# Recurrent interaction tower in 16 chunks: the half-empty last tile of layers 1 and 2 holds its one field in both partition halves and is summed by two float32r matmuls

## What was changed

Part 3 of layers 1 and 2 now has three tiles that are rounded and no longer two (SPLIT), and the rounded tiles are the last of a part and no longer the first. The last one, with the single field, is loaded with that same field in both halves, from a third transfer; its weights too stand in both halves. ScalarE rounds it in both halves. In the upper half VectorE then overwrites the rounded product with what rounding lost (`stack`), so that the tile holds high below and low above. TensorE sums the tile with two float32r matmuls, high weights and low weights, both in the late part with the lows, in place of one float32 matmul; GpSimd's subtraction does not cover it (BOTH_LOWS). `h1`, `h2` and `y_sb` now lie in the space of `pair0`, and the staging area of the weights is larger.

```diff
@@ -46,16 +46,18 @@
+
 TK = 20
 GT = 5
 PARTS = TK // GT
-SPLIT = [3, 2, 3, 2]
+SPLIT = [3, 2, 3, 3]
+BOTH_LOWS = [3, 2, 3, 2]
 MAX_SPLIT = max(SPLIT)
 SPLITS = sum(SPLIT)
 WHOLES = TK - SPLITS
-SPLIT_TILES = [(layer, part * GT + at) for layer in (1, 2) for part in range(PARTS) for at in range(SPLIT[part])]
-WHOLE_TILES = [(layer, part * GT + at) for layer in (1, 2) for part in range(PARTS) for at in range(SPLIT[part], GT)]
+SPLIT_TILES = [(layer, (part + 1) * GT - SPLIT[part] + at) for layer in (1, 2) for part in range(PARTS) for at in range(SPLIT[part])]
+WHOLE_TILES = [(layer, part * GT + at) for layer in (1, 2) for part in range(PARTS) for at in range(GT - SPLIT[part])]
 PRODS = 5
 HIGHS = 5
@@ -112,6 +114,15 @@
 def subs_until(n):
     return sum(m <= n for m in SUBS)
+
+
+def is_stacked(n):
+    return GROUPS[n].layer > 0 and GROUPS[n].part == PARTS - 1
+
+
+def stacked_until(n):
+
+    return sum(is_stacked(m) for m in range(n + 1))
 def tiles_in(g):
@@ -168,9 +179,10 @@
         wt1_sb = sb("wt1_sb", [P, 2, H1])
         wt1d_sb = sb("wt1d_sb", [D, H1])
         wt2_sb = sb("wt2_sb", [P, M1, H2])
-        h1 = sb("h1", [P, M1, ROWS])
-        h2 = sb("h2", [P, M2, ROWS])
-        y_sb = sb("y_sb", [1, ROWS])
+
+        h1 = pair0[:, 0, 0:M1, :]
+        h2 = pair0[:, 0, M1:M1 + M2, :]
+        y_sb = pair0[0:1, 1, 0, :]
         bias_sb = small_sb[:, 0:3]
         bt1_sb = small_sb[:, 3:3 + M1]
@@ -179,7 +191,7 @@
         PIECES = 2
-        stage = [xh[:, 2 * PARTS + i].rearrange("p t w -> p (t w)")[:, 0:SPLITS * S]
+        stage = [xh[:, 2 * (PARTS + i):2 * (PARTS + i + 1)].rearrange("p n t w -> p (n t w)")[:, 0:SPLITS * S]
                  .rearrange("p (t s) -> p t s", s=S) for i in range(PIECES)]
         w0_swapped = prod[:, PRODS - 1].rearrange("p t w -> p (t w)")[:, 0:T0 * S].rearrange("p (t s) -> p t s", s=S)
@@ -202,7 +214,6 @@
         s_w0sum = sem("w0_summed")
         s_whigh = sem("w_high_ready")
         s_wlow = sem("w_low_ready")
-        s_wzero = sem("w_whole_zeroed")
         s_gather = [sem(f"looked_up{c}") for c in range(CHUNKS)]
         s_x0 = [sem(f"x0_stored{i}") for i in range(2)]
         s_three = [sem(f"x0_three_loaded{i}") for i in range(2)]
@@ -214,6 +225,7 @@
         s_prod = sem("products_made")
         s_high = sem("highs_made")
         s_low = sem("lows_made")
+        s_stack = sem("stacked_lows_made")
         s_main = sem("groups_summed")
         s_lowsum = sem("lows_summed")
         s_z = [sem(f"z{layer}_read") for layer in range(3)]
@@ -236,8 +248,14 @@
         def xh_slot(c, part):
             return (c * PARTS + part) % SLOTS
-        def xh_loads(c):
-            return 2 * 16 * (c // AHEAD + 1)
+        def halves(part):
+
+            many = GT - (part == PARTS - 1)
+            pieces = [(0, 0, 2 * part * GT, GT), (HALF, 0, (2 * part + 1) * GT, many)]
+            return pieces + [(HALF, many, 2 * part * GT + many, 1)] * (many < GT)
+
+        def xh_loads(c, part):
+            return 16 * len(halves(part)) * (c // AHEAD + 1)
         def z_of(layer, c):
             return (z0, z1, z2[c % 2])[layer][:, 0:W]
@@ -246,15 +264,19 @@
             g = GROUPS[n]
             return prod[0:ROWS0 if g.layer == 0 else P, n % PRODS, 0:tiles_in(g), :]
-        def prod_sub(s):
-            many = SPLIT[GROUPS[SUBS[s]].part]
-            return prod[:, SUBS[s] % PRODS, 0:many, :]
-
-        def high_sub(s):
-            return high[:, s % HIGHS, 0:SPLIT[GROUPS[SUBS[s]].part], :]
+        def prod_sub(s, many):
+            first = GT - SPLIT[GROUPS[SUBS[s]].part]
+            return prod[:, SUBS[s] % PRODS, first:first + many, :]
+
+        def high_sub(s, many):
+            return high[:, s % HIGHS, 0:many, :]
         def low_sub(s):
-            return low[:, s % LOWS, 0:SPLIT[GROUPS[SUBS[s]].part], :]
+            return low[:, s % LOWS, 0:BOTH_LOWS[GROUPS[SUBS[s]].part], :]
+
+        def stacked(s):
+            part = GROUPS[SUBS[s]].part
+            return high[:, s % HIGHS, SPLIT[part] - 1, :]
         def piece(i):
             return slice(i * SPLITS, (i + 1) * SPLITS)
@@ -294,9 +316,9 @@
             def load_xh(c, part):
                 slot = xh_slot(c, part)
-                for lo, field in ((0, 2 * part), (HALF, 2 * part + 1)):
-                    sp.dma_start(xh[lo:lo + HALF, slot],
-                                 bass.AP(x0_rows, x0_at(c, field * GT), [[0, HALF], [1, GT * W]])
+                for lo, t, field, many in halves(part):
+                    sp.dma_start(xh[lo:lo + HALF, slot, t:t + many, :],
+                                 bass.AP(x0_rows, x0_at(c, field), [[0, HALF], [1, many * W]])
                                  ).then_inc(s_xh[slot], 16)
             store_x0(0)
@@ -320,7 +342,7 @@
                     sp.wait_ge(s_prod, INDEX[Group(2, c - AHEAD, part)] + 1)
                     load_xh(c, part)
             sp.wait_ge(s_ya, 1)
-            sp.dma_start(out.rearrange("b o -> o b"), y_sb[:]).then_inc(s_out, 16)
+            sp.dma_start(out.rearrange("b o -> o b"), y_sb).then_inc(s_out, 16)
             sp.wait_ge(s_out, 16)
         @block.gpsimd
@@ -343,7 +365,8 @@
                 if s >= LOWS:
                     pool.wait_ge(s_lowsum, s - LOWS + 1)
-                pool.tensor_tensor(low_sub(s), prod_sub(s), high_sub(s).bitcast(F32), ALU.subtract).then_inc(s_low, 1)
+                many = BOTH_LOWS[GROUPS[SUBS[s]].part]
+                pool.tensor_tensor(low_sub(s), prod_sub(s, many), high_sub(s, many).bitcast(F32), ALU.subtract).then_inc(s_low, 1)
                 if at < N_LOOKUPS and s % (2 * PARTS) < LOOKUPS:
                     look_up(at)
                     at += 1
@@ -355,12 +378,16 @@
             act.wait_ge(s_x0[0], 16 * 3)
             for i in range(PIECES):
-                act.dma_start(stage[i], w12[:, piece(i), :]).then_inc(s_stage[i], 16)
+
+                act.dma_start(stage[i][:, 0:SPLITS - 1], w12[:, i * SPLITS:(i + 1) * SPLITS - 1, :]).then_inc(s_stage[i], 16)
+                for lo in (0, HALF):
+                    act.dma_start(stage[i][lo:lo + HALF, SPLITS - 1:SPLITS],
+                                  w12[0:HALF, (i + 1) * SPLITS - 1:(i + 1) * SPLITS, :]).then_inc(s_stage[i], 16)
             act.dma_start(small_sb[:], small).then_inc(s_small, 16)
             act.dma_start(dense_t[:], dense_t_in).then_inc(s_small, 16)
             act.dma_start(w_whole[:], w12[:, 2 * SPLITS:2 * TK, :]).then_inc(s_whole, 16)
             for i in range(PIECES):
-                act.wait_ge(s_stage[i], 16)
+                act.wait_ge(s_stage[i], 3 * 16)
                 act.activation(w_high[:, piece(i), :], stage[i], ACT.Copy).then_inc(s_whigh, 1)
             act.wait_ge(s_small, 2 * 16)
@@ -412,7 +439,9 @@
                         act.wait_ge(s_main, SUBS[s - HIGHS] + 1)
                         act.wait_ge(s_low, s - HIGHS + 1)
-                    act.activation(high_sub(s), prod_sub(s), ACT.Copy).then_inc(s_high, 1)
+                        if is_stacked(SUBS[s - HIGHS]):
+                            act.wait_ge(s_lowsum, s - HIGHS + 1)
+                    act.activation(high_sub(s, SPLIT[g.part]), prod_sub(s, SPLIT[g.part]), ACT.Copy).then_inc(s_high, 1)
                 for c in range(CHUNKS):
                     if c and n == first_of(0, c) - 3:
                         copy_x0(c)
@@ -430,7 +459,7 @@
                 act.wait_ge(s_h2, m + 1)
                 act.activation(h2[:, m, :], h2_ps[m], ACT.Relu, bias=bt2_sb[:, m:m + 1]).then_inc(s_h2a, 1)
             act.wait_ge(s_y, 1)
-            act.activation(y_sb[:], y_ps, ACT.Copy).then_inc(s_ya, 1)
+            act.activation(y_sb, y_ps, ACT.Copy).then_inc(s_ya, 1)
         @block.vector
         def _(dve):
@@ -444,9 +473,6 @@
                 dve.wait_ge(s_whigh, i + 1)
                 dve.tensor_tensor(w_low[:, piece(i), :], stage[i], w_high[:, piece(i), :].bitcast(F32),
                                   ALU.subtract).then_inc(s_wlow, 1)
-            dve.wait_ge(s_whole, 16)
-            for layer in (1, 2):
-                dve.memset(w_whole[HALF:P, layer * WHOLES - 1, :], 0.0).then_inc(s_wzero, 1)
             dve.wait_ge(s_w0sum, 1)
             def multiply(n):
@@ -462,7 +488,7 @@
                 else:
                     slot = xh_slot(g.chunk, g.part)
                     rows, one = P, xh[:, slot]
-                    dve.wait_ge(s_xh[slot], xh_loads(g.chunk))
+                    dve.wait_ge(s_xh[slot], xh_loads(g.chunk, g.part))
                     dve.wait_ge((None, s_xk1, s_xk2)[g.layer], g.chunk + 1)
                     other = (None, xk1, xk2[g.chunk % 2])[g.layer][:, 0:W]
@@ -471,8 +497,16 @@
                     dve.wait_ge(s_main, n - PRODS + 1)
                     if subs_until(n - PRODS):
                         dve.wait_ge(s_low, subs_until(n - PRODS))
+                    if is_stacked(n - PRODS):
+                        dve.wait_ge(s_stack, stacked_until(n - PRODS))
```

(28 more changed lines are left out.)

## The program it belongs to

```python
x0 = xk = e                      # (2048, 39, 16): 39 looked-up embeddings of 16 numbers
for idx, (W, b) in enumerate(params):          # W: (39, 39, 128), then (39, 64, 128) twice
    z = relu(jnp.einsum('bhd,bkd,hks->bsd', x0, xk, W) + b[None, :, None])
    if idx != 2:
        xk = z[:, :64, :]
        direct.append(z[:, 64:, :])
    else:
        direct.append(z)
z = jnp.sum(jnp.concatenate(direct, axis=1), axis=-1)
h = relu(concat([z, dense_ctx], axis=1) @ W_top1 + b_top1)
y = relu(h @ W_top2 + b_top2) @ W_top3
```

## Baseline

| what | value |
|---|---|
| time, median of 3 runs | 371.67 us (371.13 to 375.89) |
| the profiled execution, its own time | 370.71 us |
| span of its slowest core, and of all cores | 368.9 us (364.8 to 368.9) |
| TensorE, busy share of the span | 88% |
| GpSimd | 75% |
| VectorE | 63% |
| ScalarE | 42% |
| TensorE in the chain that ended last | 81% |

### Its profile

One profiled execution on the slowest core, in us unless ns is written; L12 is line 12 of the kernel. 1 busy time (PEld: TensorE's weight loads), 2 busy tenths in 40 slices (PEclk: granted clock), 3 DMA queues, 4 the chain that ended last, 5 costly groups with the idle time before them and its releaser, 6 DMA issues.

```text
span 368.9 us, 5454 instructions; the slowest of 8 cores (364.8 to 368.9 us)
## 1 busy us (share of the span) xinstructions
PE 323.0 (88%) x1884; PEld 293.7 (80%) x1884; DVE 231.5 (63%) x198; ACT 154.8 (42%) x266; POOL 276.5 (75%) x214
## 2 busy tenths in 40 slices
PE   0006478599999999999999999999999999999997
PEld 0005357499999999999999999999999999999985
DVE  1002263676777868686868686868686886868510
ACT  0021051427272727272727272727272636354313
POOL 2776046756989898989898989898989693939630
PEclk9999579699999999999999999999999999999999
DMA  3169999999999998989799989998989899800000
GB/s 100 13 172 238 231 210 229 234 230 227 229 216 232 209 215 165 226 166 225 144 225 197 220 154 226 189 234 166 223 171 227 169 223 205 189 1 2 1 2 0
DMA packets 36962, 63.99 MB, mean 173 GB/s; under 512 B 22299, under 2 KB 25980, under 8 KB 36806
## 3 DMA queue, kind: packets, MB, share of 16 engines
q1 hardware_dynamic: 33506, 59.49, 73.4%
q10 hardware_dynamic: 868, 3.48, 3.5%
q0 software_dynamic: 2560, 0.66, 3.0%
HBM read 62.58 MB, written 1.03 MB: 172 GB/s over the span
## 4 chain that ended last, share of the span: by engine, by line
PE 81%; DMA 11%; POOL 3%; issue 3%; SPq 1%; ACT 0%; DVE 0%; DVEq 0%
PE z L523 18%; PE z L513 11%; PE z L530 10%; PE z_odd L523 9%; PE z_even L523 9%; PE z_even L530 5%; PE z_odd L530 5%; PE z L542 5%; DMA xh<-x_rows 4%; DMA x_rows<-emb 3%; PE z_even L542 3%; PE z_odd L542 2%; POOL emb L329 2%; DMA emb<-in_table_dram,rows_sb 2%; DMA ids_sb<-in_ids_dram 2%
## 5 line engine op out<-in xcount | busy, mean ns | idle before, releaser
L346 POOL TENSOR_TENSOR low<-prod,high 128x768 fp32r<-128x768 f32 (+1 forms) x128 | 197.0, 1559 | 55.7 <-ACT high L415 54.8
L415 ACT ACTIVATE high<-prod 128x768 fp32r<-128x768 f32 (+1 forms) x128 | 91.2, 734 | 90.8 <-DVE prod L474 90.3
L474 DVE TENSOR_TENSOR prod<-xh,xk 128x1280 f32<-128x1280 f32 x64 | 92.0, 1482 | 35.4 <-ACT xk L368 30.2
L523 PE MATMUL z<-prod,w_whole 128*128 128x256 f32 x320 | 82.6, 390 | 8.4 <-ACT direct L368 5.8
L329 POOL DMA_INDIRECT emb<-in_table_dram,rows_sb x80 | 77.8, 972 | 15.4 <-issue 12.3
L523 PEld LDWEIGHTS z<-prod,w_whole 128*128 128x128 f32 x320 | 57.8, 196 | 14.6 <-ACT direct L368 6.0
L513 PE MATMUL z<-prod,w_sb 117*128 117x256 f32 (+1 forms) x224 | 55.8, 391 | 8.2 <-DVE prod L474 8.2
L474 DVE TENSOR_TENSOR prod<-xh,xk_odd 128x1280 f32<-128x1280 f32 x32 | 46.3, 1484 | 14.7 <-POOL low L346 7.4
L530 PE MATMUL z<-high,w_high 128*128 128x256 f32 x160 | 54.1, 363 | 0.0
L474 DVE TENSOR_TENSOR prod<-xh,xk_even 128x1280 f32<-128x1280 f32 x32 | 46.5, 1485 | 10.6 <-POOL low L346 7.4
L513 PEld LDWEIGHTS z<-prod,w_sb 117*128 117x128 f32 (+1 forms) x224 | 41.9, 197 | 13.6 <-issue 8.6
(11 more groups left out here) (63 smaller groups left out, 332.9 us busy)
## 6 DMA issues: line engine op xcount, KB each, us to landing
xh<-x_rows SPq DMA_DIRECT2D x128, 320.0 KB, 10.0
pair<-x_rows SPq DMA_DIRECT2D x48, 273.0 KB
x_three<-x_rows SPq DMA_DIRECT2D x48, 39.0 KB
emb<-in_table_dram,rows_sb POOLq DMA_INDIRECT x80, 7.8
xh<-in_w_dram ACTq DMA_DIRECT2D x2, 640.0 KB, 8.3
w_whole<-in_w_dram ACTq DMA_DIRECT2D x1, 1280.0 KB, 17.9
wt_sb<-in_W_top_dram SPq DMA_DIRECT2D x2, 512.0 KB, 14.2
x_rows<-emb SPq DMA_DIRECT2D x16, 32.0 KB, 2.9
```

What stands on the lines that cost most here:

```text
L346: pool.tensor_tensor(low_sub(s), prod_sub(s), high_sub(s).bitcast(F32), ALU.subtract).then_inc(s_low, 1)
L415: act.activation(high_sub(s), prod_sub(s), ACT.Copy).then_inc(s_high, 1)
L474: dve.tensor_tensor(prod_tiles(n), one, other.unsqueeze(1).broadcast_to([rows, many, W]), ALU.mult).then_inc(s_prod, 1)
L523: pe.matmul(acc, w_whole[:, whole_at(g.layer, g.part) + at, :], prod_tiles(n)[:, SPLIT[g.part] + at, :], start=first, stop=False)
```

## Expected

The prediction took TensorE to bound the steady part: 32 x 0.19 = 6.1 us less, from 371.7 to 365.6 us, then a little allowed for the other engines and DMA gave 366.3 us, range 364.6 to 371.5 us.

## Timing with the edit

The kernel now needs 6.3% more time.

The kernel takes 397.84 us (median of 4 runs, 396.69 the lowest) where the kernel before takes 373.78 us beside it: a ratio of 1.0635, 95% interval 1.0515 to 1.0754. The change makes it slower by 24 us. The profiled execution took 397.91 us, and its slowest core has a span of 396.1 us (all cores 388.0 to 396.1).

A forecast was written before the change was run, and what follows sets the result against it.

The forecast's parts named there:

- TensorE bounds the steady part: Steady part: TensorE is busy all 50.00 us of each stretch, so its savings shorten the kernel unless another engine becomes the limit.
- 32 groups save 6.1 us: TensorE, 2 layers and 16 chunks: 0.24 us replaces 0.43 us in each group, taking 371.7 to 365.6 us.
- VectorE's 32 subtractions: VectorE: estimated 0.35 us each, 0.7 us a chunk, where it waits about 3 us a chunk for GpSimd.
- the 0.04 given to slower by over 2%: Whole kernel: chance 0.04 for slower by over 2%, beside 0.89 for within 2% and 0.07 for faster by over 2%.
- The rival: Ring of GpSimd, VectorE and ScalarE becomes the limit: each subtraction holds up GpSimd 0.35 us, TensorE starves, end near 377 us.
- ScalarE's extra 256 columns and the loads cost little: ScalarE rounds 256 more columns, about 0.2 us a group, at half load; DMA moves the same bytes in less time.

## Looking back

### Why the prediction was wrong

The main cause: each chunk holds one subtraction on VectorE, 64x256 with two inputs in SBUF, that meets three subtractions of GpSimd back to back and ends only 0.3 us after the last of them. It takes 4.59 us, where the same instruction takes 0.42 us with GpSimd idle. VectorE makes the products that all others wait for; so the chunk grew from 18.68 to 20.83 us. This happens in ten chunks, and these ten grew by 21.5 us together (10 x 2.15) of the 24 by which the kernel grew, from 373.8 to 397.8 us, where 366.3 us had been forecast; the rest lies in the first and the last chunks. With the subtraction left out and all else of the change kept the kernel took 367.1 us; with an instruction of the same length but one input in SBUF in its place, 367.4 us; with the subtraction alone added to the kernel before, 393.7 us. Beside these runs the kernel before took 372.4 us.

The length of a chunk in the steady part shows where the time is. It is worked out from the traces: the start of VectorE's first product of layer 1 in chunk 12, less that in chunk 3, over nine, in the median of the 8 cores.

| kernel | us a chunk | time, us |
|---|---|---|
| before | 18.7 | 372 to 374 |
| after | 20.8 | 397.8 |
| after, subtraction left out | 18.3 | 367.1 |
| after, one-input reduction in its place | 18.3 | 367.4 |
| before, with the subtraction added | 20.8 | 393.7 |
| after, look-ups between GpSimd's subtractions | 18.6 | 376.1 |
| after, a reduction of 0.28 us ahead of the subtraction | 20.9 | 400.1 |

Point by point:

- *TensorE bounds the steady part, and what it saves comes off the end if nobody else becomes the limit.* The first half was right, the condition failed. TensorE was busy 50.00 of 50 us before and 45.5 to 45.8 after.
- *A float32 tile costs 0.43 us and two float32r matmuls 0.24 us, so 32 groups save 6.1 us.* Right in the steady part. With the subtraction left out the chunk is 18.28 us and was 18.68: 0.40 us for two groups, 6.4 us over 16 chunks, against 2 x 0.19 = 0.38 forecast. The whole kernel then gained 1.3% (0.8 to 1.8%), about 5 us of 372.35; the first three chunks (first product of layer 1 of the first chunk to that of the fourth) took 57.2 us and not 55.2 (median of the cores), and why is open.
- *VectorE's 32 subtractions take an estimated 0.35 us each, 0.7 us a chunk, beside 3 us of waiting.* This is the step that failed, and with it the 0.04 given to slower by over 2% became the outcome. The estimate scaled the product's 1.48 us for 1280 columns down to 256, as if the two were alike. They are not: the product has one input in SBUF and one in PSUM (`xk`), the subtraction has both in SBUF, as GpSimd's has. Alone the subtraction takes 0.42 us, so the scaling was nearly right for an idle GpSimd; in this kernel the mean is 1.96 us (62.8 us in all), and 4.59 + 0.57 = 5.16 us a chunk. Those 4.5 us more than forecast used up the 3 us of waiting and what the engine had in reserve: with 46 to 47 of 50 us busy VectorE now sets the pace.
- *GpSimd, with hardly more than 1 us left, might be held up for 0.35 us by each subtraction, and the kernel would end near 377 us.* The rival named the pair of engines but had the direction and so the size wrong. GpSimd's subtractions kept their times (1838 ns for 128x768, where it was 1830 before); it was VectorE that stood still, for as long as GpSimd's run lasted. The sum went by the length of the short instruction, where it should have gone by the length of the run of GpSimd's instructions that it meets.
- *ScalarE's extra 256 columns and the loads cost little.* Right: both stay in the kernel that took 367.1 us.

On the two inputs the Trainium skill, "SBUF — State Buffer", section "Who interferes with whom", bears. It says that a VectorE instruction with two SBUF inputs contends with a GpSimd instruction that reads SBUF, and that one with at most one SBUF input does not, unless it runs in a mode that uses both of VectorE's ports. This case agrees. With two inputs the subtraction took 4.59 or 0.57 us beside GpSimd's subtractions, 0.42 us with GpSimd idle and 0.45 us beside a look-up; with one input in SBUF the reduction took 0.42 us always and the product 1.48 to 1.49 us always.

The same section of the Trainium skill says that the shared pair of ports is an exclusive lock, and that the order of issue decides who blocks. For the length of the hold-up the measurement decides: VectorE's record starts 0.02 us before GpSimd's run and it still waits for three instructions, 4.3 us, and it waits for all three as well when it comes 0.20 us after the start of the first.

The order of GpSimd's queue is the other half of the cause. With its five look-ups a chunk moved so that one stands behind each subtraction of layer 1 that precedes VectorE's, the unchanged subtraction took 0.42 to 1.6 us in the steady part (the 32 of a core 26 to 34 us in all, where they had taken 62 to 66), and the kernel 376.1 us instead of 397.8. That is still 1.0% above the kernel before. Its chunk, 18.64 us, is hardly shorter than the 18.68 us of before, and its end, from the first product of the last chunk on, takes 43.6 us and not 41.0 (median of the cores); GpSimd holds 29% of the chain that ended last, and what it costs there was not tested.

Open: why VectorE was kept out for three instructions in the steady part and let in after one in the last chunks. Asking 0.20 us into GpSimd's run, not 0.02 us before it, left the hold-up at 4.38 us, so it is not the order of arrival at its start. What goes with it in the traces is GpSimd's backlog: VectorE got in only where the input of GpSimd's next subtraction had been ready for at most 1.9 us, and in the steady part it had been ready for some 5 us. Those places also had no look-ups any more, and no run parts the two. That both engines are held by one read path is the reading that fits; the runs show only which instructions exclude each other.

### What to carry to other kernels

Before an elementwise instruction is given to VectorE, look where its two inputs lie and what GpSimd does at that moment: with both in SBUF and a GpSimd at 46 of 50 us, price it by the longest run of GpSimd's instructions that it can meet (here 4.3 us), not by its columns. A free share of VectorE (38 of 50 us busy) says little where one long stall sits in front of the products that all engines wait for. A look-up between GpSimd's subtractions shortened the stall to 1.6 us at most. Instructions with one input in SBUF met none here, the product with its other input in PSUM and the reduction with no other input; the subtraction itself with one input in PSUM was not tried.

### What the runs showed of the hardware that was not expected

- A subtraction of 64x256 on VectorE with both inputs in SBUF took 0.42 us with GpSimd idle, 0.45 us beside a look-up and 4.59 us beside three back-to-back subtractions of GpSimd, which were not slowed (4.27 us for the three).
- In the steady part VectorE did not get in between two of GpSimd's instructions, nor by asking 0.20 us later; a look-up between them let it in (1.6 us and less). In chunks without look-ups, where GpSimd's next input was at most 1.9 us old, it got in within a run, in 1.28 to 1.49 us for instance, and GpSimd's next subtraction of 128x768 then took 2.03 us where 1.84 is usual.
- A reduction of the same 64x256 elements with one input in SBUF took 416 to 419 ns in all 32 cases.
